# Two of four token rows transformed wholly on VectorE instead of partly on TensorE, in a language-model tower with a Hadamard feed-forward layer

### What does this kernel compute?

```python
def fwht(x):                       # Walsh-Hadamard transform over the last dim (512)
    n = x.shape[-1]; h = 1
    while h < n:
        x = x.reshape(-1, n // (2 * h), 2, h)
        a, b = x[:, :, 0, :], x[:, :, 1, :]
        x = jnp.stack([a + b, a - b], axis=2).reshape(-1, n)
        h *= 2
    return x / sqrt(n)
h = rms_norm(rms_norm(emb[x]) @ proj.T)                # 16 x 256 tokens, 128 words, width 512
h = h + attention(layernorm(h))                        # 16 heads of 32, squared scores, causal, then Wo
x = fwht(layernorm(h) * SU_ug) / 64
x = silu(x @ W_gate.T * ...) * (x @ W_up.T * ...)      # 2048 wide
h = h + fwht(x * SU_dp) / 64 @ W_down.T * ...
```

### What does the change do?

For blocks 2 to 7, rows 0 and 1 go through all nine butterfly steps on VectorE (18 half butterflies instead of 4), and the transpose DMA then writes the result straight into xT; the mix, the copy to xT's high half and the subtraction to its low half are left out for them. Rows 2 and 3 keep the mix. The slots of the Wo projection go from (19, 21, 23, 25) to (19, 20, 22, 24), those of the low half from (21, 23, 25, 27) to (20, 22, 24, 26); the mixes of rows 2 and 3 stay at slots 28 and 30. Blocks 0 and 1 are as before.

```diff
--- before.py
+++ after.py
@@ -44,6 +44,8 @@
             7: ((3, 0), (3, 1)), 8: ((3, 2), (3, 3))}
 NEXT_AT = (12, 14, 18, 25)
 
+LATER = {WO_AT: (19, 20, 22, 24), X_LOW_AT: (20, 22, 24, 26), X_MIX_AT: (24, 26, 28, 30)}
+
 HEADS_AT0 = (4, 8, 12, 16)
 O_AT0 = (5, 9, 13, 16)
 O_FLIP_AT0 = (6, 10, 14, 17)
@@ -83,7 +85,15 @@
 
 
 def later(n, slots):
-    return slots if by_matmul(n) else tuple(s + 1 for s in slots)
+    return slots if by_matmul(n) else LATER[slots]
+
+
+def whole(n, m):
+    return not by_matmul(n) and m < 2
+
+
+def mixes(n, m):
+    return 4 * n + m if by_matmul(n) else 2 * n + 2 + m
 
 
 def first(n):
@@ -251,7 +261,7 @@
         tab_stored idp_land pg_land0 pg_land1 pg_land2 pg_land3 pg_land4 pt_land0 pt_land1 pt_land2 pt_land3 pt_land4 ps_done
         onehotT_ready onehot_ready count_ready count_copied picked p_done ph_done pl_done
         heads_ready den_done rden_done vl_copied o_summed o_done oh_done ol_done o_flipped oT_done
-        wo_ready h1_done bn_done mv_done ve_done rstd_done xs_done xa_done xm_done xh_done xl_done
+        wo_ready h1_done bn_done mv_done ve_done rstd_done xs_done xa_done xw_done xm_done xh_done xl_done
         flip_ready xc_done xhada_ready xThi_done xT_done
         gate_ready up_ready silu_done a_done ah_done al_done y_ready y_done y_last_done""".split()
         S = {n: sem(n) for n in names}
@@ -397,7 +407,13 @@
 
             def x_turn(n, m):
                 sp.wait_ge(S["xl_done"], 4 * n + m + 1)
-                sp.wait_ge(S["xhada_ready"], 4 * n + m)
+                if whole(n, m):
+                    if m == 0:
+                        sp.wait_ge(S["up_ready"], FT * n)
+                    nc.sync.dma_start_transpose(xT[:, :, :, m * P:(m + 1) * P].rearrange("p l k t -> p (l k) t"),
+                                                x16.rearrange("p l d -> p (l d)")).then_inc(S["xn_land"], 16)
+                    return
+                sp.wait_ge(S["xhada_ready"], mixes(n, m))
                 nc.sync.dma_start_transpose(xn16.rearrange("p (k t) -> p k t", t=P),
                                             x16.rearrange("p l d -> p (l d)")).then_inc(S["xn_land"], 16)
 
@@ -893,7 +909,7 @@
                                 way, g = fetched(n, s // 4, m)
                                 dve.wait_ge(S[f"pt_land{way}"], 16 * g + 16)
                         if s == 1:
-                            dve.wait_ge(S["xhada_ready"], 4 * n)
+                            dve.wait_ge(S["xhada_ready"], mixes(n, 2))
                         dve.wait_ge(S["pl_done"], i - 1)
                         nc.vector.tensor_tensor(prod[:, s % 2, :], halves_of[:, 0, s % 4, :], halves_of[:, 1, s % 4, :], ALU.add)\
                             .then_inc(S["ps_done"], 1)
@@ -952,7 +968,7 @@
                                                ALU.mult, ALU.subtract).then_inc(S["xl_done"], 1)
 
             def xT_low(n, m):
-                dve.wait_ge(S["xThi_done"], 4 * n + m + 1)
+                dve.wait_ge(S["xThi_done"], mixes(n, m) + 1)
                 c = slice(m * P, (m + 1) * P)
                 nc.vector.tensor_tensor(xT[:, 1, :, c], PICK[1][:, :].rearrange("p (k t) -> p k t", t=P), xT[:, 0, :, c],
                                         ALU.subtract).then_inc(S["xT_done"], 1)
@@ -985,9 +1001,18 @@
                 nc.vector.tensor_scalar(ve[:, m:m + 1], mv[:, 1:2], 1e-5, None, ALU.add).then_inc(S["ve_done"], 1)
                 dve.wait_ge(S["xl_done"], i)
                 dve.wait_ge(S["ol_done"], QUADS * n + QUADS)
-                nc.vector.scalar_tensor_tensor(wide[:, :], row, mv[:, 0:1], su_b[:, :], ALU.subtract, ALU.mult)\
-                    .then_inc(S["xs_done"], 1)
+                nc.vector.scalar_tensor_tensor(x_mid if whole(n, m) else wide[:, :], row, mv[:, 0:1], su_b[:, :],
+                                               ALU.subtract, ALU.mult).then_inc(S["xs_done"], 1)
                 dve.wait_ge(S["xs_done"], i + 1)
+                if whole(n, m):
+                    butterfly(halves(wide[:, :], 1), halves(x_mid, 1)).then_inc(S["xa_done"], 1)
+                    dve.wait_ge(S["xa_done"], i + 1)
+                    for k in range(1, 8):
+                        to, come = (wide[:, :], x_mid) if k % 2 == 0 else (x_mid, wide[:, :])
+                        butterfly(halves(to, 1 << k), halves(come, 1 << k)).then_inc(S["xw_done"], 1)
+                        dve.wait_ge(S["xw_done"], 14 * (n - 2) + 7 * m + k)
+                    butterfly(halves(wide[:, :], 2 * P), halves(x_mid, 2 * P)).then_inc(S["xm_done"], 1)
+                    return
                 butterfly(halves(x_mid, P), halves(wide[:, :], P)).then_inc(S["xa_done"], 1)
                 dve.wait_ge(S["xa_done"], i + 1)
                 butterfly(halves(wide[:, :], 2 * P), halves(x_mid, 2 * P)).then_inc(S["xm_done"], 1)
@@ -998,7 +1023,7 @@
                 low_at, mix_at, wo_at = later(n, X_LOW_AT), later(n, X_MIX_AT), later(n, WO_AT)
                 if s in low_at:
                     x_low(n, low_at.index(s))
-                if s in mix_at:
+                if s in mix_at and not whole(n, mix_at.index(s)):
                     xT_low(n, mix_at.index(s))
                 if s in wo_at:
                     row_sum(n, wo_at.index(s))
@@ -1290,8 +1315,8 @@
                 copy(o16[:, 0, :], wide[:, :]).then_inc(S["oh_done"], 1)
 
             def xT_high(n, m):
-                act.wait_ge(S["xhada_ready"], 4 * n + m + 1)
-                if m == 0:
+                act.wait_ge(S["xhada_ready"], mixes(n, m) + 1)
+                if m == 0 or m == 2 and not by_matmul(n):
                     act.wait_ge(S["up_ready"], FT * n)
                 copy(xT[:, 0, :, m * P:(m + 1) * P], PICK[1][:, :].rearrange("p (k t) -> p k t", t=P))\
                     .then_inc(S["xThi_done"], 1)
@@ -1652,7 +1677,7 @@
                     pe.wait_ge(S["xc_done"], m + 1)
                 else:
                     pe.wait_ge(S["xn_land"], 16 * (4 * (n - 1) + m + 1))
-                pe.wait_ge(S["xT_done"], 4 * n + m)
+                pe.wait_ge(S["xT_done"], mixes(n, m))
                 if first(n) and m == 0:
                     pe.wait_ge(S["hada16_ready"], 1)
                 if n == 1 and m == 0:
@@ -1725,7 +1750,9 @@
                 if s < FT:
                     i = FT * b + s
                     if s == 0:
-                        pe.wait_ge(S["xT_done"], 4 * b + 4)
+                        pe.wait_ge(S["xT_done"], mixes(b, 4))
+                        if b > 1:
+                            pe.wait_ge(S["xn_land"], 16 * (4 * b - 2))
                         pe.wait_ge(S["y_done"], 3 * b - 2)
                     if s >= 2:
                         pe.wait_ge(S["a_done"], i - 1)
```

### What does the profiler show before the change?

How to read it: one execution, slowest core, us unless ns; L and a number is a source line. 1 busy time by engine, 2 the same in 40 slices (tenths; PEclk the granted TensorE clock), 3 DMA queues, 4 the chain that set the end, 5 groups by cost and what they waited for, 6 DMA issues and landing times.

```text
span 1304.6 us, 18006 instructions
## 1 busy us (share of the span) xinstructions
PE 1226.0 (94%) x6718; PEld 584.9 (45%) x6718; DVE 660.7 (51%) x1252; ACT 436.0 (33%) x828; POOL 574.7 (44%) x492
## 2 busy tenths in 40 slices
PE   7865879889999999999999999999999999999998
PEld 4552334334444444444444444444444444444444
DVE  2589599555564545544644545454554454451110
ACT  4874665521243023411432134302341143212210
POOL 1462487411575237531764166523753176311210
PEclk9987889999999999999999999999999999999999
DMA  9810144543452344333443345234433343120000
GB/s 322 309 33 1 33 73 87 107 97 65 113 106 59 95 104 106 65 81 90 109 93 73 87 107 106 51 96 104 106 65 81 93 109 82 33 73 9 1 1 32
DMA packets 230904, 112.86 MB, mean 87 GB/s; under 512 B 209400, under 2 KB 210736, under 8 KB 230320
## 3 DMA queue, kind: packets, MB, share of 16 engines
q1 hardware_dynamic: 219632, 77.52, 26.6%
q0 software_dynamic: 10240, 33.56, 9.3%
q10 hardware_dynamic: 960, 0.75, 0.2%
HBM read 52.82 MB, written 9.70 MB: 48 GB/s over the span
## 4 chain that ended last, share of the span: by engine, by line
PE 77%; DVE 9%; POOL 5%; ACT 4%; issue 3%; DMA 2%; SPq 0%; ACTq 0%; DVEq 0%; POOLq 0%
PE bank L1434 24%; PE bank L1435 24%; PE bank L1436 24%; DMA att<-ids_b 1%; POOL p L529 1%; PE bank L1610 1%; DVE wd L689 1%; POOL h_row L556 1%; POOL hid L580 1%; DVE a L1036 1%; PE bank L1429 1%; DVE h L677 1%; ACT sg L1147 1%; PE bank L1660 1%; PE bank L1499 1%
## 5 line engine op out<-in xcount | busy, mean ns | idle before, releaser
L1434 PE MATMUL bank<-xT,wgu 128*128 128x512 f16 x1024 | 391.4, 382 | 4.7 <-DVE a L1036 2.8
L1435 PE MATMUL bank<-xT,wgu 128*128 128x512 f16 x1024 | 391.3, 382 | 0.0
L1436 PE MATMUL bank<-xT,wgu 128*128 128x512 f16 x1024 | 391.0, 382 | 0.0
L580 POOL TENSOR_TENSOR hid<-a,hid 128x512 f16<-128x512 f32 x128 | 174.4, 1362 | 171.5 <-ACT hid L1150 171.3
L1036 DVE SCALAR_TENSOR_TENSOR a<-bank,kap,sg 128x512 f32<-128x512 f32 x128 | 96.0, 750 | 299.5 <-PE bank L1436 225.3
L1434 PE MATMUL bank<-wd,hid 128*128 128x512 f16 x512 | 195.2, 381 | 0.0
L1436 PE MATMUL bank<-wd,hid 128*128 128x512 f16 x512 | 195.1, 381 | 0.0
L1435 PE MATMUL bank<-wd,hid 128*128 128x512 f16 x512 | 195.1, 381 | 0.0
L1434 PEld LDWEIGHTS bank<-xT,wgu 128*128 128x128 f16 x1024 | 101.1, 99 | 125.1 <-issue 6.3
L1436 PEld LDWEIGHTS bank<-xT,wgu 128*128 128x128 f16 x1024 | 100.8, 98 | 123.0 <-issue 3.8
L1435 PEld LDWEIGHTS bank<-xT,wgu 128*128 128x128 f16 x1024 | 100.7, 98 | 118.7 <-issue 2.8
(11 more groups left out here) (223 smaller groups left out, 1470.0 us busy)
## 6 DMA issues: line engine op xcount, KB each, us to landing
out<-a SPq DMA_DIRECT2D x24, 256.0 KB
wgu<-in_L_ffn_W_gate SPq DMA_DIRECT2D x4, 1024.0 KB, 14.8
wgu<-in_L_ffn_W_up SPq DMA_DIRECT2D x4, 1024.0 KB, 15.0
wd<-in_L_ffn_W_down SPq DMA_DIRECT2D x4, 1024.0 KB, 15.8
out<-h_row SPq DMA_DIRECT2D x8, 256.0 KB
hid<-att_table,ids_p POOLq DMA_INDIRECT x72, 3.6
xT<-in_L_tok_proj_weight SPq DMA_DIRECT2D x1, 1024.0 KB, 8.6
p<-in_L_attn_Wq SPq DMA_DIRECT2D x1, 1024.0 KB, 12.0
```

The costliest lines, as they stand in the source:

```text
L580: nc.gpsimd.tensor_tensor(hid[:, 1, s, :], a32[:, :], hid[:, 0, s, :], ALU.subtract)\
L1434: mm(dst, w[0], v[0], start=first, stop=False)
L1435: mm(dst, w[0], v[1], start=False, stop=False)
L1436: return mm(dst, w[1], v[0], start=False, stop=final)
```

### How long did it take before?

| what | value |
|---|---|
| time, median of 3 | 1307.95 us (1307.59 to 1308.22) |
| the profiled execution | 1306.45 us, its span 1304.6 us |
| busy: PE, DVE, ACT, POOL | 1226.0, 660.7, 436.0, 574.7 us |
| chain that ended last | PE 77%, DVE 9%, POOL 5%, ACT 4% |
| one VectorE output sum of block b (L1044) | 0.75 us |
| one low half (L951); one high half (ScalarE, L1150) | 0.75 us; 0.72 us |
| one half butterfly, 128x256 f32 (L645, L646) | 0.42 us, the second starts 0.34 us after the first |
| 995 to 1025 us, in three stretches of 10 us | PE 10.00 each, granted clock 1.00; DVE 6.59, 6.87, 6.54 |

### What was expected?

TensorE was taken to bound these blocks, busy 10.00 us of every 10; after the change the path runs through VectorE. Spared mixes are more than given back: +1.4 us a block, six blocks, +9 us, so 1317 us, range 1309 to 1327.

### Did it help?

Run time went up by 1.2%.

The changed kernel takes 1323.63 us, the one before 1307.95 us: ratio 1.0121, 95% interval 1.0100 to 1.0142. It is slower by about 16 us. The profiled execution took 1323.39 us with a span of 1321.5 us, 16.9 us longer than before.

What follows compares the result with a forecast made beforehand.

Steps and rivals of the forecast that it cites:

- The saving: On TensorE, blocks 2 to 7: two spared mixes, 0.86 us a block; with the gap 1.14 us, 6.8 us in all.
- the closed gap before the third: TensorE's only gap in a block's row work, about 0.28 us before the third mix, lost if nothing else waited.
- the case that both waits vanish: VectorE's chain and transposes 2.6 us a block shorter than added, mixes' time won: 1301 us; faster was given 0.11.
- The chain: VectorE in program order: rows 0 and 1 about 9.8 us each, rows 2 and 3 behind; row 2 ends about 1024.4.
- The first wait: TensorE before row 2's mix: transpose lands near 1027.8, wanted near 1026.5, a wait of 1.3 us.
- The last wait: TensorE before row 3's mix: transpose lands at 1034.7, TensorE there at 1033.4, a wait of 1.3 us again.
- The sum: Last mix and slot behind it end at 1037.7 against 1036.26: +1.4 us a block, six blocks, +9 us.

### Why was the prediction right, and which of its terms were mis-sized?

The main cause of the measured outcome, 1323.6 us against 1308.0, is that VectorE, which works the four rows of a block one behind another, became the path to TensorE's last two mixes. Each whole row adds seven pairs of half butterflies, 5.5 us, and two such rows push rows 2 and 3 so far back that TensorE waits for their transposes, in two holes of 1.0 and 2.5 us a block. About 5.6 us of these waits, over six blocks, come from a gather that the earlier slots delayed, and 3.4 us more from TensorE's lower clock. With six of the nine butterfly pairs of these rows left out and all else kept, the kernel took 1300.6 us, with no wait before a mix. With one whole row instead of two, and the gathers put ahead, it took 1305.96 us against 1306.45 before, with no wait for a transpose.

**The saving.** The prediction said that two spared mixes a block and the closed gap before the third are worth 1.14 us a block, 6.8 us in all, if nothing waits. With six of the nine butterfly pairs left out, so that nothing waits, the block period was 140.21 us against 141.35 and the kernel 7.5 us faster. That step held, and so did the 1301 us that the prediction gave for the case that both waits vanish.

**The chain.** It said that a whole row takes 9.8 us and that the low half of row 2 ends about 28.5 us after row 0's sum begins. Measured were 9.8 us, and an end at 1036.84 after a start at 1008.38, 28.5 us. The butterflies with short strides cost the same 0.42 us as those with long ones, and the second of a pair starts 0.34 us after the first. The Trainium skill's page "VectorE: DVE Perf Modes", section "The TRN2 errata — SBUF-src ops pay a fixed extra latency per instruction", gives an f32 addition as (N + 151) / 0.96 ns; for 256 elements that is an estimate of 424 ns, and the trace agrees with 0.42 us.

**The first wait.** Forecast 1.3 us before the mix of row 2, measured a hole of 1.0 us. The prediction put the transpose at 3.4 us, between the 3.15 of row 2's and the 3.7 of row 1's in the kernel before (issued at 1014.21, used by ScalarE at 1017.90); row 2's took 3.1 us.

**The last wait.** This is the term that was mis-sized: forecast 1.3 us, measured 2.5. The prediction's chain of row 3 went from row 2's low half straight on to row 3's sum. It left out GpSimd. Each row's sum adds values that a gather fetches (h_row), and the earlier slots put row 3's gather behind row 2's rstd, the reciprocal standard deviation, in GpSimd's program, so the sum waited 0.93 us for it (0.8 to 1.05 us over the six blocks). The rest of the difference is that TensorE arrived earlier, since its first wait was 0.3 us shorter than forecast. With the gathers of rows 2 and 3 one slot sooner, and nothing else changed, the wait before the last mix fell from 2.3 to 1.34 us as the profile counts it, and the ratio to the kernel before from 1.0121 to 1.0063. Whole rows with the old slots gave 1.0064.

**The clock.** Not forecast. In two of six blocks of the profiled execution TensorE's granted clock fell from 2.4 to 1.2 GHz for about 3.4 us right behind the holes of 1.0 and 2.5 us, 1.7 us lost each time. With holes of 0.9 and 1.5 us, in the two runs that repaired GpSimd's order, it fell in none of twelve. The size of a hole does not settle it: the steady block with the longest second hole, 2.6 us, kept the upper clock, and in block 1 a hole of 2.7 us that every kernel has was followed by the lower clock in one profiled execution of eight. What decides whether it falls stays open. The Trainium skill's page "TensorE: Matmul & The Clock Gate", section "What's actually happening", has the gate at these two levels and ties them to how busy TensorE has been; that agrees with the pitch of 0.43 us in place of 0.216 in the trace.

**The sum.** Over the profiled execution, in us: spared mixes -5.2 (12 x 0.43), the closed gap -1.7 (6 x 0.28), holes before the mixes of row 2 +5.9, before the mixes of row 3 +14.7, the lower clock +3.4. That makes +17.1; the first matmul of the last block came 16.84 us later than before, and the span grew by 16.9. The forecast had +1.4 us a block and 9 us; measured were +2.3 us a block, plus the clock. Direction and range held. Of what the forecast lacked, 0.9 us a block, about 5.6 us in all, is the gather, and 3.4 us the clock; together that is 9.0 us where 7.9 (16.9 less 9) were missing, since the transposes took 3.1 to 3.3 us and not 3.4, and the second hole of the last block was shorter, 2.15 us. Neither term stood in the prediction, so that the time still fell inside 1309 to 1327 us is owed to the width of the range: the profiled slowdown was 16.9 us in place of 9.

**What the prediction took the slots for.** It gave the earlier slots of the projection and the low halves no cost of their own. Made alone, they took the kernel to 1314.1 us (ratio 1.0045), since they put another gather, that of the attention table, behind row 3's rstd, where it went out 0.3 us after row 2's transpose; the transpose then took 4.3 us instead of 3.15. In the last block, which has no such gather, it took 3.14 us in the same trace. With that gather one slot sooner the ratio was 1.0009, and it was row 1's transpose, 0.78 us behind the gather, that took 4.1 us, where TensorE does not wait for it. In the changed kernel this cost does not show, as there the gather (1041.09) meets neither transpose (1036.87 and 1044.78, 3.1 and 3.3 us). That the two transfers share something is inferred from these times, from the last block and from the repair; what they share was not tried.

### What carries over to other kernels?

Before work is moved from the busiest engine to one that is half idle, add up the other engine's program from its first instruction of the stage to the one that the busy engine waits for: here 5.5 us a row was free once (one whole row: block period 141.08 us, against 141.53 with none and the same slots) and not twice. When slots are moved, move with them everything that stands in the same in-order program, gathers above all; otherwise a gather that went out early comes to stand behind an instruction that waits, and lands late or beside a transfer that the busy engine needs. And price a new hole in a saturated TensorE above its length, as it can bring the lower clock with it, here 1.7 us in two blocks of six.

### What did the runs show that was not expected?

A change of slots that leaves the work alone cost 6 us through the order of one GpSimd program. A transpose DMA of 3.15 us took 4.3 us when a gather was issued 0.3 us behind it, and 4.1 us when it was issued 0.8 us ahead. And two holes of 1.0 and 2.5 us, about 8 us apart, were followed by TensorE's clock at 1.2 GHz in two blocks of six, while behind holes of 0.9 and 1.5 us it stayed at 2.4 GHz in twelve; behind one hole of 2.7 us, in all eight profiled kernels, it fell once.
